# Four low parts of feed-forward weights made in six pieces each during the expert tiles, from two stage buffers in turn

## What was changed

GpSimd makes the low part of each of chunks 0 to 3 in six pieces of 128 x 128 elements, one piece behind the scatter of each of tiles 2 to 7 of every eight. Chunks 0 to 3 take turns in the two buffers of `stage`, and the loads of chunks 1 to 3 are issued at other places. Chunks 4 to 7 stay in one piece each. To have the semaphores for it, the counts `fill` and `preset`, and `masks` and `tables`, are joined, and the numbers waited for are raised to suit.

```diff
+PIECES = 6
+SOON = NC1 // 2
...
+        def staged(c):
+            return c % 2 if c < SOON else 0
+        def staged_before(c):
+            return sum(staged(k) == staged(c) for k in range(c))
...
-            sp.wait_ge(done("fill"), 1)
+            sp.wait_ge(done("preset"), 1)
...
                 if c == 0:
                     sp.wait_ge(done("w0_lo0"), NCS // 2)
-                wait(sp, done("w1_lo"), c)
-                sp.dma_start(stage[:, 0], ffn_w[:, c * CHUNK:(c + 1) * CHUNK]).then_inc(done("w1_in"), 16)
+                if c == 1:
+                    sp.wait_ge(done("w0_lo1"), 4)
+                wait(sp, done("w1_lo"), PIECES * (c - 1 if c < SOON else c))
+                sp.dma_start(stage[:, staged(c)], ffn_w[:, c * CHUNK:(c + 1) * CHUNK]).then_inc(done(f"w1_in{staged(c)}"), 16)
 
             weights_in(0)
+            weights_in(1)
             for m in range(PAIRS):
                 slots_in(m)
-                if m >= 7 and m % 4 == 3 and m // 4 < NC1 // 2:
-                    weights_in(m // 4)
+                if m >= 9 and m % 4 == 1 and (m - 1) // 4 < NC1 // 2:
+                    weights_in((m - 1) // 4)
             weights_in(NC1 // 2)
...
                     if split:
-                        wait(pe, done("w1_lo"), c + 1)
+                        wait(pe, done("w1_lo"), PIECES * (c + 1))
...
             def split1(c):
-                act.wait_ge(done("w1_in"), 16 * (c + 1))
-                act.activation(w_hi[c][:], stage[:, 0], ACT.Copy).then_inc(done("w1_hi"), 1)
+                act.wait_ge(done(f"w1_in{staged(c)}"), 16 * (staged_before(c) + 1))
+                act.activation(w_hi[c][:], stage[:, staged(c)], ACT.Copy).then_inc(done("w1_hi"), 1)
...
-            def split1(c):
+            def split1(c, first=0, end=PIECES):
                 pool.wait_ge(done("w1_hi"), c + 1)
-                pool.tensor_tensor(w_lo[c][:], stage[:, 0], w_hi[c][:].bitcast(F32), ALU.subtract).then_inc(done("w1_lo"), 1)
+                at = slice(first * CHUNK // PIECES, end * CHUNK // PIECES)
+                pool.tensor_tensor(w_lo[c][:, at], stage[:, staged(c), at], w_hi[c][:, at].bitcast(F32), ALU.subtract)\
+                    .then_inc(done("w1_lo"), end - first)
...
             for i in range(FIT):
                 rows_out(i)
-                if i % 8 == 2 and i // 8 < NC1 // 2:
-                    split1(i // 8)
+                if i % 8 >= 2 and i // 8 < NC1 // 2:
+                    split1(i // 8, i % 8 - 2, i % 8 - 1)
```

## The computation

```python
x = x + tanh(g_xattn[0]) * xattn0(layernorm(x), ctx, ctx)
x = x + tanh(g_ffn[0]) * moe(layernorm(x), Wr, Wg, Wu, Wd, Sg, Su, Sd, Wsg)   # 8 experts, top 2, and a shared one
x = x + tanh(g_xattn[1]) * xattn1(layernorm(x), ctx, lens, ...)
x = x + tanh(g_ffn[1]) * ffn(layernorm(x), w_gate, w_up, w_down)
# ffn: silu(x @ w_gate.T) * (x @ w_up.T) @ w_down.T, 1024 hidden units
```

## Where the time went without the edit

| what | before |
|---|---|
| median of 3 runs | 533.76 us (532.94 to 535.74) |
| the profiled execution | 531.58 us, span 529.8 us |
| mean granted TensorE clock | 0.977 of full speed |
| TensorE matmul busy | 469.8 us, 89% of the span |
| TensorE weight load busy | 368.9 us, 70% |
| VectorE busy | 301.0 us, 57% |
| ScalarE busy | 238.9 us, 45% |
| GpSimd busy | 184.1 us, 35% |

### One profiled run, no edit

How to read it: one execution, slowest core, us unless ns; L and a number is a source line. 1 busy time by engine, 2 the same in 40 slices (tenths; PEclk the granted TensorE clock), 3 DMA queues, 4 the chain that set the end, 5 groups by cost and what they waited for, 6 DMA issues and landing times. The chain is left out here.

```text
span 529.8 us, 8320 instructions
## 1 busy us (share of the span) xinstructions
PE 469.8 (89%) x2688; PEld 368.9 (70%) x2688; DVE 301.0 (57%) x657; ACT 238.9 (45%) x481; POOL 184.1 (35%) x216
## 2 busy tenths in 40 slices
PE   0888689999998999999995789998799999999995
PEld 0555467878786777777774677776588878788784
DVE  3679977854333443434347699999663453543332
ACT  0376546332325454454321688988623223323322
POOL 2774313056640554544427567863100000000000
PEclk9999789999999999999998889999999999999998
DMA  7991045542223434433157310100000000010011
GB/s 278 342 333 58 0 120 138 136 117 80 90 83 109 141 92 140 115 127 110 62 129 144 56 32 30 33 1 1 1 1 1 0 22 20 0 40 1 0 41 40
DMA packets 35126, 43.18 MB, mean 82 GB/s; under 512 B 10800, under 2 KB 29104, under 8 KB 34960
## 3 DMA queue, kind: packets, MB, share of 16 engines
q1 hardware_dynamic: 30112, 27.83, 18.6%
q0 software_dynamic: 4272, 12.49, 8.2%
q10 hardware_dynamic: 704, 2.38, 1.2%
HBM read 26.05 MB, written 16.63 MB: 81 GB/s over the span
## 5 line engine op out<-in xcount | busy, mean ns | idle before, releaser
L1448 DVE TENSOR_TENSOR h_sb<-s_sb,wide 128x512 f32<-128x512 f32 x32 | 22.0, 688 | 69.1 <-PE wide L405 54.3
L2104 POOL DMA_INDIRECT rows_y<-y_e,target x39 | 37.5, 963 | 66.4 <-ACT y_e L1297 65.4
L1037 ACT ACTIVATE s_sb<-wide 128x512 f32<-128x512 f32 x32 | 19.1, 598 | 79.9 <-PE wide L405 79.9
L864 PE MATMUL wide<-wx,xe 128*128 x156 | 53.0, 462 | 1.3 <-ACT xe L1284 1.3
L403 PE MATMUL wide<-f_xt,w_hi 128*128 128x512 f32 (+1 forms) x128 | 51.4, 401 | 0.5 <-DVE f_xt L1397 0.5
L405 PE MATMUL wide<-f_xt,w_lo 128*128 128x512 f32 (+1 forms) x128 | 50.0, 391 | 0.0
L404 PE MATMUL wide<-f_xt,w_hi 128*128 128x512 f32 (+1 forms) x128 | 49.9, 390 | 0.0
L2097 POOL DMA_INDIRECT slots_x<-xn,slot x32 | 31.3, 979 | 39.4 <-DVE slot L1791 22.4
L1259 ACT ACTIVATE s_sb<-wide 128x512 f32<-128x512 f32 x24 | 14.4, 598 | 58.9 <-PE wide L405 44.6
L864 PEld LDWEIGHTS wide<-wx,xe 128*128 128x128 f32 x156 | 29.1, 190 | 12.4 <-issue 2.6
L403 PE MATMUL wide<-xt,ws_hi 128*128 128x512 f32 x88 | 35.3, 401 | 0.6 <-DVE s_sb L1718 0.6
(11 more groups left out here) (238 smaller groups left out, 1214.0 us busy)
## 6 DMA issues: line engine op xcount, KB each, us to landing
slots_x<-fill SPq DMA_DIRECT2D x1, 5070.0 KB, 24.9
x_in<-slots_x SPq DMA_DIRECT2D x19, 260.0 KB, 2.8
stage<-in_ffn_w SPq DMA_DIRECT2D x8, 384.0 KB, 3.4
x_sb<-rows_y POOLq DMA_DIRECT2D x6, 512.0 KB, 7.7
stage<-in_moe_w SPq DMA_DIRECT2D x6, 384.0 KB, 8.7
wx<-in_moe_w SPq DMA_DIRECT2D x10, 128.0 KB, 2.5
ctxv<-in_ctx_v ACTq DMA_DIRECT2D x1, 1024.0 KB, 7.9
y<-rows_y SPq DMA_DIRECT2D x2, 512.0 KB, 5.1
```

The costliest lines, as they stand in the source:

```text
L864: mm = pe.matmul(bank[i % 2][:, 0:GU], xe[:, i % 3, kk * P:(kk + 1) * P], wx[:, bass.ds(at_expert[i] + kk * GU, GU)], start=kk == 0, stop= ...
L1037: act.activation(s_sb[:, c % 2, :], bank[c % 2][:, :], ACT.Silu).then_inc(done(p + "silu"), 1)
L1448: dve.tensor_tensor(h_sb[:, c % 2, :], s_sb[:, c % 2, :], bank[2 + c % 2][:, :], ALU.mult) .then_inc(done(p + "t"), 1)
L2104: pool.indirect_dma_start(out=rows_y, out_offset=bass.IndirectOffsetOnAxis(ap=target[:, i:i + 1], axis=0), in_=y_e[:, i % 4, :], in_offset ...
```

## Expected

The prediction took TensorE, at 2.48 us a tile, to set the pace of the expert tiles. Removing 0.6 us lost for each of four chunks gave 533.8 - 2.4 = 531.4 us, taken as 531.5, range 529.8 to 533.9.

## Timing with the edit

The kernel now needs 0.5% less time.

| what | before | after |
|---|---|---|
| median of 14 runs each | 532.57 us (530.29 to 539.37) | 529.82 us (526.78 to 533.95) |
| ratio after / before | | 0.995, 95% interval 0.9929 to 0.997 |
| the profiled execution | 531.58 us, span 529.8 us | 533.95 us, span 532.2 us |
| first to last scatter of result rows | 96.31 us | 93.64 us |
| GpSimd's low part of a chunk, in the expert tiles | 4 x 1.82 us | 24 x 0.46 to 0.47 us |

What follows compares the result with a forecast made beforehand.

Steps and rivals of the forecast that it cites:

- TensorE sets the pace of the expert tiles at 2.48 us: In the 39 expert tiles, about 170 to 266 us, TensorE runs without gaps, one tile taking 2.48 us.
- each chunk loses 0.6 us, 2.4 us in all: Four times in the expert tiles, two tiles take 5.58 us where 4.96 were due; 2.4 us on TensorE's path.
- a piece takes 0.35 us and holds VectorE for about 0.3 us: Behind scatters in expert tiles: 0.30 us by length, 0.35 us with fixed cost; VectorE held about 0.3 us per tile.
- a piece fits into GpSimd's idle time: In each expert tile GpSimd idles about 1.5 us, so 0.35 us more fits.
- a hold within the 0.9 us of slack vanishes: In an ordinary expert tile h_e is ready 0.9 us before TensorE loads it; a 0.3 us hold costs nothing.
- the second stage buffer touches no wait that ends last: At the chunk loads: second buffer and moved loads affect no wait that ends last, as loads were already early.
- each piece might delay its tile by its own length, 539.8 us: Expert tiles, strongest opposing case: 24 x 0.35 = 8.4 us lost against 2.4 saved; slower by over 0.5% had 0.06.
- within 0.5%: Whole kernel: the outcome that its time changes by no more than 0.5%, given chance 0.58.
- faster by over 0.5%: Whole kernel: the outcome that it gets faster by more than 0.5%, given chance 0.36.

## Looking back

### Why the prediction was right, and which of its terms were off

**The main cause.** While GpSimd subtracted a chunk (1.82 us), VectorE's sum of the row weights, which reads two operands in SBUF, did not finish (1.84 us against a usual 0.15 us). The product `h_e`, which TensorE transposes next, stood behind it in VectorE's order and came too late for TensorE, four times in the kernel. In an ordinary tile `h_e` has a slack: it is ready 0.9 us before TensorE loads it. With pieces of 0.47 us the hold on VectorE is shorter than that slack, and TensorE never waits for `h_e`. This is worth 2.67 us of trace (96.31 to 93.64 us from first to last scatter), and the runs give the ratio 0.995 (0.9929 to 0.997), 2.75 us between medians of 532.57 and 529.82 us. It was shown from both sides: with the pieces undone and all else kept, the stretch was 96.28 us and the ratio 1.0022; with only the order of VectorE changed in the kernel before, so that `h_e` stands ahead of the sums, the stretch was 93.64 us and the ratio 0.9952 (0.9911 to 0.9994), although GpSimd worked as before.

On VectorE and GpSimd together, the Trainium skill says under "SBUF — State Buffer", section "Who interferes with whom", that a VectorE instruction with two SBUF inputs contends with a GpSimd instruction that reads SBUF, and that one with at most one SBUF input, outside VectorE's two-port modes, does not. The traces agree: under a subtraction the row-weight sum (two inputs in SBUF) took 1.60 us, and the product (one in SBUF, one in PSUM) took its usual 0.33 us.

**That TensorE sets the pace of the expert tiles at 2.48 us.** Right: eight tiles take 19.88 us after the change, 2.485 us each, though single distances between scatters lie between 2.20 and 2.77 us there.

**That each chunk loses 0.6 us, 2.4 us in all.** Right in kind, a little small. The prediction measured it over two tiles, the one with the subtraction and the next. The third still took 2.55 us (182.92 - 180.37), 0.07 us more than its due, and over eight tiles the loss was 20.56 - 19.88 = 0.68 us, or 2.7 us for four chunks. The waits on record do not give this number: before the change TensorE's matmuls waited 1.5 us for `h_e` and its weight loads 3.8 us, and the loss lies between the two.

**That a piece takes 0.35 us and holds VectorE for about 0.3 us.** The piece was mis-sized: it takes 0.47 us. The subtraction took 1.82 us for 768 columns, 1.00 for 384 and 0.47 for 128. From the first and the last that is 2.11 ns for a column and 0.20 us for each instruction, where 0.05 us had been guessed. The hold seen on VectorE was 0.23 us in 16 of the 24 pieces (target rows at 0.44 us on average against 0.21 us). In the others the scatter ahead of the piece came later in its tile, and the piece began when VectorE had finished its sums. The term that was mis-sized cost nothing, because the slack of 0.9 us was nearly four times as large as the hold. That a piece fits into GpSimd's idle time held too: behind a piece it still idled 0.7 to 1.3 us before the next scatter.

**That a hold within the 0.9 us of slack vanishes.** Right. Of these 0.9 us 0.7 us are left with six pieces. With two pieces of 1.00 us the limit shows: behind the first, `h_e` ended 0.04 us before it was taken; behind the second, where the row-weight sum took 1.35 us, TensorE's weight load waited, and the stretch was 0.70 us longer than with six. The loss was somewhat less than what lay beyond the slack. By the sum's extra time the second piece made `h_e` 1.20 us late, 0.30 us beyond the slack, and cost 0.18 us each time; the whole chunk made it 1.69 us late, 0.79 us beyond, and cost 0.68 us.

**That the second stage buffer touches no wait that ends last.** True of the changed kernel, where the buffer brings no time of its own (with it and without the pieces, ratio 1.0022). But it is needed: with six pieces and one buffer ScalarE waited 11.8 us for loads in front of three copies, TensorE's matmuls waited 5.0 us for the `h_e` behind them, and the kernel took 536.82 us, ratio 1.0059 (1.0022 to 1.0095). The prediction counted the buffer as harmless and did not say that the pieces depend on it.

**That each piece might delay its tile by its own length, 539.8 us.** This did not come about: eight tiles with six pieces take 19.88 us, eight times the length of a plain one.

**The time itself.** 531.5 us was forecast from 533.76 us, the median of three runs. With 14 runs the kernel before stood at 532.57 us, and 2.75 us below that is the measured 529.82 us. Of the 1.68 us between forecast and result 1.19 us lie in this starting value, 0.35 us in the size of the gain (2.75 against 2.4 us), and the rest in rounding. The result lies only 0.02 us above the lower end of the range, and the ratio stands on the border between "within 0.5%" and "faster by over 0.5%"; on which side it fell is luck.

The single runs scatter by more than the change is worth, and most of that goes with the clock. In the 31 runs of the kernel before that were timed beside the experiments, a straight line gives 0.4 us less for each 0.001 of mean granted clock. Measured from that line, an estimate with an error of 0.2 to 0.4 us, the kernels stand at -2.9 us (the change), +0.1 us (pieces undone), -1.7 us (two pieces), +2.9 us (six pieces, one buffer) and -2.6 us (product first). The stretch from first to last scatter had changed by -2.67, -0.03, -1.97, +3.18 and -2.67 us. So the stretch accounts for the whole effect, and the joined counts and the moved loads cost nothing that can be seen.

### What to carry to other kernels

When a small operation of VectorE takes ten times its usual length, look for a GpSimd operation that began with it, and compare the length of the hold with the slack of what stands behind it in VectorE's order. Only what goes beyond that slack can cost time, so either cut the GpSimd work into pieces shorter than the slack, or put the operation that TensorE waits for ahead of the ones that can be held; the second took two lines here and gained as much (ratio 0.9952). Work that is spread over more tiles keeps its source buffer longer, so count the time that is left for the next load, or give it a second buffer.

### What the runs showed of the hardware

- GpSimd's scatters do not hold VectorE as its subtraction does. In the kernel before with the product first, a row-weight sum at 178.43 us took 0.15 us while a scatter ran from 177.68 to 178.68 us.
- The recorded starts do not tell which operation will be held. In the kernel before, the row-weight sum began 0.01 us behind the subtraction (175.79 against 175.78 us) and took 1.84 us. In the kernel after, it began 0.01 us behind the piece (180.45 against 180.44 us) and took 0.15 us, and the target rows, which read SBUF only, were held in its place.
- In the run with two pieces, the hold of the second piece began 0.3 us ahead of that piece's recorded start (180.85 against 181.17 us), while the scatter ahead of it was still on record. Why is left open; the records of GpSimd are rough.
- The stretch ahead of the expert tiles differs from one execution to the next by more than the change is worth: the first scatter of result rows began at 169.87 to 174.62 us in the six traces, and GpSimd's 32 scatters of input rows spread over 47.2 to 49.1 us. From the first of these to the first scatter of result rows it was 62.35 to 62.38 us in the four traces with a granted clock of 1.00 there, and 64.36 and 65.20 us in the two with 0.97. Over that, a difference of 2.7 us in one profile can only be read inside the stretch where the change acts.
